# Index loaded from ScalarE's queue, gathers ahead of the weight additions, bias added last, adapter product behind each bank

**Profile.** The page is one execution under the profiler, slowest core; times in us unless marked ns, Lnnn a source line. Parts: engine busy times, 40 slices in busy tenths (PEclk is TensorE's granted clock), DMA queues, the critical chain, the costliest instruction groups (busy, mean ns, idle before and its releaser), DMA issues.

```text
span 189.2 us, 2290 instructions
## 1 busy us (share of the span) xinstructions
PE 177.6 (94%) x852; PEld 139.6 (74%) x852; DVE 116.1 (61%) x151; ACT 73.3 (39%) x99; POOL 24.4 (13%) x30
## 2 busy tenths in 40 slices
PE   7969993999999999999999999999999999999990
PEld 5747582768888887888866868868888888788870
DVE  3647984989999999950337209259992275520014
ACT  4215526730665859427402211390440735225000
POOL 1229560327003000000003020000000000000000
PEclk9999999699999999999999999999999999999998
DMA  6999990209101223597309700005000000502305
GB/s 179 301 356 391 384 362 27 107 5 288 49 0 23 88 86 141 210 261 269 148 0 278 280 0 0 0 3 222 2 0 0 3 0 0 222 0 98 129 0 222
DMA packets 12555, 24.28 MB, mean 128 GB/s; under 512 B 1536, under 2 KB 1536, under 8 KB 12544
## 3 DMA queue, kind: packets, MB, share of 16 engines
q1 hardware_dynamic: 11520, 20.98, 32.4%
q0 software_dynamic: 1024, 3.15, 4.9%
HBM read 15.74 MB, written 8.39 MB: 128 GB/s over the span
## 4 chain that ended last, share of the span: by engine, by line
PE 75%; DMA 9%; SPq 5%; ACT 3%; DVE 3%; issue 2%; POOL 1%; DVEq 0%; ACTq 0%
PE g L723 13%; PE g L727 13%; PE g L719 13%; PE h L719 10%; PE h L723 10%; PE h L727 10%; DMA w_raw<-w 5%; DMA b_raw<-lora_b,b_at 4%; SPq L211 3%; ACT fa L367 3%; PE h L778 2%; SPq L208 2%; PE h L771 2%; DVE fb L613 2%; PE g L771 1%
## 5 line engine op out<-in xcount | busy, mean ns | idle before, releaser
L334 ACT ACTIVATE x_hi<-x_sb 128x1024 fp32r<-128x1024 f32 (+1 forms) x32 | 30.3, 951 | 49.1 <-PE h L719 13.2
L509 DVE TENSOR_TENSOR x_lo<-x_sb,x_hi 128x1024 fp32r<-128x1024 f32 (+1 forms) x20 | 20.3, 1020 | 20.2 <-ACT x_hi L334 20.1
L719 PE MATMUL g<-x_hi,w_hi 128*128 128x512 f32 x96 | 30.6, 399 | 0.0
L727 PE MATMUL g<-x_hi,w_lo 128*128 128x512 f32 x96 | 30.1, 395 | 0.0
L719 PE MATMUL h<-x_hi,w_hi 128*128 128x512 f32 x64 | 22.0, 415 | 2.0 <-DVE w_hi L631 1.6
L509 DVE TENSOR_TENSOR x_over<-x_sb,x_hi 128x1024 fp32r<-128x1024 f32 x12 | 14.7, 1223 | 13.3 <-ACT x_hi L334 13.3
L719 PEld LDWEIGHTS g<-x_hi,w_hi 128*128 128x128 f32 x96 | 18.2, 191 | 4.6 <-issue 0.8
L727 PEld LDWEIGHTS g<-x_hi,w_lo 128*128 128x128 f32 x96 | 18.4, 192 | 3.9
L723 PE MATMUL g<-x_lo,w_hi 128*128 128x512 f32 x64 | 20.7, 399 | 0.0
L723 PE MATMUL h<-x_lo,w_hi 128*128 128x512 f32 x64 | 20.1, 390 | 0.0
L727 PE MATMUL h<-x_hi,w_lo 128*128 128x512 f32 x64 | 20.1, 389 | 0.0
(11 more groups left out here) (69 smaller groups left out, 238.2 us busy)
## 6 DMA issues: line engine op xcount, KB each, us to landing
x_sb<-x SPq DMA_DIRECT2D x32, 256.0 KB, 5.4
out<-fa SPq DMA_DIRECT2D x24, 256.0 KB, 2.3
w_raw<-w SPq DMA_DIRECT2D x16, 256.0 KB, 7.9
out<-fb SPq DMA_DIRECT2D x8, 256.0 KB, 2.2
a_raw<-lora_a,a_at POOLq DMA_INDIRECT x8, 4.7
b_raw<-lora_b,b_at POOLq DMA_INDIRECT x4, 6.1
idx_sb<-idx POOLq DMA_DIRECT2D x1, 4.0 KB, 7.7
bias_sb<-bias POOLq DMA_DIRECT2D x1, 4.0 KB, 7.0
```

The lines of the kernel that those rows point to most:

```text
L334: nc.scalar.activation(x_high(s, p, k), x_source(p, k), ACT.Copy).then_inc(x_hi_done[p], 1)
L509: nc.vector.tensor_tensor(x_low(s, p, k), x_source(p, k), x_high(s, p, k).bitcast(F32), ALU.subtract).then_inc(x_lo_done[p], 1)
L719: return nc.tensor.matmul(bank[j][:], w_high(p, k)[:, j * P:(j + 1) * P], x_high(s, p, k), start=start, stop=False, skip_group_check=p in ...
L727: return nc.tensor.matmul(bank[j][:], w_low(p, k)[:, j * P:(j + 1) * P], x_high(s, p, k), start=False, stop=(k == HALF - 1), skip_group_ch ...
```

**Old kernel.**

- time, median of 3 runs: 190.76 us (189.83 to 190.99)
- profiled execution: 191.0 us, span in the trace 189.2 us
- TensorE (PE): busy 177.6 us, 94% of the span, 852 matmuls
- VectorE (DVE): busy 116.1 us, 61%
- ScalarE (ACT): busy 73.3 us, 39%
- GpSimd (POOL): busy 24.4 us, 13%
- granted TensorE clock, mean: 0.987 of full speed
- DMA: 24.28 MB, mean 128 GB/s

**Computes.**

```
# x: (8, 256, 1024) f32, idx: (8,) one adapter of 32 for each sequence
base = einsum('bti,oi->bto', x, W) + b             # W: 1024 x 1024
h    = einsum('bti,bir->btr', x, lora_As[idx])     # rank 16
out  = x + base + einsum('btr,bro->bto', h, lora_Bs[idx]) * 2
```

**Modification.** The index is loaded by ScalarE's queue as its first instruction, where GpSimd had loaded it after the first tile of x; the bias is loaded by SyncE behind all the loads of the first super. GpSimd issues the first gather of B right after the two gathers of A, ahead of the additions of the identity to A11 and A22. The bias goes into the sum in VectorE's c11 instead of ScalarE's fh. In the first super ScalarE and VectorE make hs and the rows of B ahead of the sums S1 and T1. In A22T4 and S4B22 the low-rank matmul of a bank follows right behind the last matmul of that bank; and the first k of a product now does its last bank apart from the others.

```diff
@@ -227,6 +227,7 @@
                     load_x(0, B12, k)
             for k in range(HALF):
                 load_x(0, B22, k)
+            sp.dma_start(bias_sb[:], bias).then_inc(bias_loaded, 16)
 
             for s in range(SUPERS):
                 for j in range(HALF):
@@ -295,12 +296,9 @@
                 nc.gpsimd.tensor_tensor(b_raw[:, 0:HALF * P], b_raw[:, 0:HALF * P], b_raw[:, HALF * P:], ALU.subtract
                                         ).then_inc(b_diffed, 1)
 
-
-            pool.wait_ge(x_loaded[B21][0], 16)
-            pool.dma_start(idx_sb[:], idx.to_broadcast([P, BATCH])).then_inc(idx_loaded, 16)
-            pool.dma_start(bias_sb[:], bias).then_inc(bias_loaded, 16)
             pool.wait_ge(at_made, 3)
             gather_a(0, 0)
+            gather_b(0, 0)
             pool.wait_ge(ident_made, 1)
             for k in range(HALF):
                 pool.wait_ge(w_loaded[0][k], 16)
@@ -308,8 +306,6 @@
             for k in range(HALF):
                 pool.wait_ge(w_loaded[3][k], 16)
                 nc.gpsimd.tensor_tensor(diagonal(a22, k), diagonal(a22, k), ident[:], ALU.add).then_inc(a22_added, 1)
-                if k == 1:
-                    gather_b(0, 0)
             gather_a(0, 1)
             gather_b(0, 1)
 
@@ -372,8 +368,7 @@
                     act.wait_ge(h_done, 12 * s + j + 1)
                     if s >= 1:
                         act.wait_ge(fa_stored[j], s * 3 * 16)
-                    nc.scalar.activation(fa[:, j, :], h[j][:], ACT.Identity, bias=bias_sb[:, j:j + 1]
-                                         ).then_inc(h_read, 1)
+                    nc.scalar.activation(fa[:, j, :], h[j][:], ACT.Copy).then_inc(h_read, 1)
 
             def f2(s):
                 for j in range(HALF):
@@ -391,6 +386,7 @@
                     act.wait_ge(fa_stored[j], (s * 3 + 2) * 16)
                     biased(s, j, fa, 16 * s + 12 + j + 1, HALF + j)
 
+            act.dma_start(idx_sb[:], idx.to_broadcast([P, BATCH])).then_inc(idx_loaded, 16)
             for k in range(HALF):
                 act.wait_ge(x_loaded[B21][k], 16)
                 high_x(0, A12B21, k)
@@ -400,16 +396,15 @@
                 act.wait_ge(x_loaded[B11][k], 16)
                 high_x(0, A11B11, k)
             h_first(0, 0)
+            b_sign(0, 0)
+            hs_high(0, 0)
             act.wait_ge(s1_done, 1)
             high_w(S1T1, PAIRS[0])
-            b_sign(0, 0)
-            hs_high(0, 0)
             act.wait_ge(t1_done, 1)
             high_x(0, S1T1, PAIRS[0])
-            act.wait_ge(bias_loaded, 16)
-            fh(0)
             act.wait_ge(s1_done, 2)
             high_w(S1T1, PAIRS[1])
+            fh(0)
             act.wait_ge(t1_done, 2)
             high_x(0, S1T1, PAIRS[1])
             h_first(0, 1)
@@ -427,6 +422,7 @@
             high_x(0, S3T3, PAIRS[0])
             act.wait_ge(s3_done, 1)
             high_w(S3T3, PAIRS[0])
+            act.wait_ge(bias_loaded, 16)
             f2(0)
             act.wait_ge(t3_done, 2)
             high_x(0, S3T3, PAIRS[1])
@@ -598,7 +594,8 @@
                 for j in range(HALF):
                     dve.wait_ge(g_done, 16 * s + j + 1)
                     dve.wait_ge(h_read, 12 * s + j + 1)
-                    nc.vector.tensor_tensor(fa[:, j, :], g[j][:], fa[:, j, :], ALU.add).then_inc(g_read, 1)
+                    nc.vector.scalar_tensor_tensor(out=fa[:, j, :], in0=g[j][:], scalar=bias_sb[:, j:j + 1],
+                                                   in1=fa[:, j, :], op0=ALU.add, op1=ALU.add).then_inc(g_read, 1)
 
             def c22(s):
                 for j in range(HALF):
@@ -643,17 +640,19 @@
             for k in range(HALF):
                 low_w(A11B11, k)
                 low_x(0, A11B11, k)
+            add_h(0, 0)
+            split_b(0, 0)
+            hs_low(0, 0)
             make_s1(0)
-            add_h(0, 0)
             make_t1(0, 0)
-            hs_low(0, 0)
-            split_b(0, 0)
             make_s1(1)
+            low_x(0, S1T1, PAIRS[0])
+            low_w(S1T1, PAIRS[0])
             make_t1(0, 1)
-            for k in PAIRS:
-                low_x(0, S1T1, k)
-                low_w(S1T1, k)
+            low_w(S1T1, PAIRS[1])
+            dve.wait_ge(bias_loaded, 16)
             c11(0)
+            low_x(0, S1T1, PAIRS[1])
             add_h(0, 1)
             for i in range(2):
                 make_t2(0, i)
@@ -727,7 +726,17 @@
                 return nc.tensor.matmul(bank[j][:], w_low(p, k)[:, j * P:(j + 1) * P], x_high(s, p, k),
                                         start=False, stop=(k == HALF - 1), skip_group_check=p in ONTO)
 
-            def product(s, p, bank, js, free=None, again=False, more=False, done=None):
+            def low_rank(c, half, j, bank, done):
+                tile = half * HALF + j
+                nc.tensor.matmul(bank[j][:], b_rows[:, c, tile * P:(tile + 1) * P], hs[:, c, :],
+                                 start=False, stop=True, skip_group_check=True).then_inc(done, 1)
+
+            def low_rank_ready(s, c):
+                pe.wait_ge(hs_lo_done, ROWS * (2 * s + c + 1))
+                pe.wait_ge(b_split, 2 * s + c + 1)
+
+            def product(s, p, bank, js, free=None, again=False, more=False, done=None, adapter=None):
+
 
 
 
@@ -735,29 +744,31 @@
                     pe.wait_ge(x_hi_done[p], x_made(s, p, k))
                     if s == 0:
                         pe.wait_ge(w_hi_done[p], w_made(p, k))
-                    for j in js:
-                        if k == 0 and free is not None and free[1] + j + 1 > 0:
-                            pe.wait_ge(free[0], free[1] + j + 1)
-                        first = high(s, p, k, j, bank, start=(k == 0 and p not in ONTO))
-                        if j == js[0] and (k == 0 and not again and (s > 0 or p > 0) or k > 0 and not more):
-
-                            first.then_inc(ring_read, 1)
-                        if k == HALF - 1:
-                            pe.wait_ge(x_lo_done[p], x_made(s, p, k))
-                            high_low(s, p, k, j, bank)
-                            if s == 0:
-                                pe.wait_ge(w_lo_done[p], w_made(p, k))
-                            last = low_high(s, p, k, j, bank)
-                            if done is not None:
-                                last.then_inc(done, 1)
-                    if k < HALF - 1:
+                    if k == HALF - 1:
+                        groups = [(j,) for j in js]
+                    elif k == 0 and len(js) > 1:
+                        groups = [js[:-1], js[-1:]]
+                    else:
+                        groups = [js]
+                    for group in groups:
+                        for j in group:
+                            if k == 0 and free is not None and free[1] + j + 1 > 0:
+                                pe.wait_ge(free[0], free[1] + j + 1)
+                            first = high(s, p, k, j, bank, start=(k == 0 and p not in ONTO))
+                            if j == js[0] and (k == 0 and not again and (s > 0 or p > 0) or k > 0 and not more):
+
+                                first.then_inc(ring_read, 1)
                         pe.wait_ge(x_lo_done[p], x_made(s, p, k))
-                        for j in js:
+                        for j in group:
                             high_low(s, p, k, j, bank)
                         if s == 0:
                             pe.wait_ge(w_lo_done[p], w_made(p, k))
-                        for j in js:
-                            low_high(s, p, k, j, bank)
+                        for j in group:
+                            last = low_high(s, p, k, j, bank)
+                            if k == HALF - 1 and adapter is not None:
+                                low_rank(*adapter, j, bank, done)
+                            elif k == HALF - 1 and done is not None:
+                                last.then_inc(done, 1)
 
             def h_of(s, c):
                 for row in range(ROWS):
@@ -773,15 +784,6 @@
                                                 x_sb[:, quarter, k % HALF, tokens], start=(k < 4), stop=(k >= 4))
                 last.then_inc(hp_done, 1)
 
-            def low_rank(c, half, j, bank, done):
-                tile = half * HALF + j
-                nc.tensor.matmul(bank[j][:], b_rows[:, c, tile * P:(tile + 1) * P], hs[:, c, :],
-                                 start=False, stop=True, skip_group_check=True).then_inc(done, 1)
-
-            def low_rank_ready(s, c):
-                pe.wait_ge(hs_lo_done, ROWS * (2 * s + c + 1))
-                pe.wait_ge(b_split, 2 * s + c + 1)
-
             pe.wait_ge(warm_made, 1)
             for _ in range(WARM):
                 nc.tensor.matmul(g[3][:, 0:WARM_N], warm[:, 0:P], warm[:], start=True, stop=True)
@@ -814,12 +816,8 @@
                     low_rank(1, 1, j, h, h_done)
                 product(s, S3T3, g, every, free=(g_read, 16 * s + 4), done=g_done)
 
```

(8 more changed lines are left out.)

**After the run.** Faster: a run takes 4.4% less time than it did.

The changed kernel takes 181.76 us in the median (181.45 to 184.07) against 190.72 us: 0.956 of the time before, 95% interval 0.948 to 0.963. That is 9.0 us won, 2.2 us more than the point forecast, and inside the range. The profiled execution took 181.49 us, its span is 179.6 us; so the two spans differ by 9.6 us.

The account below looks back on a forecast made before the run. TensorE was taken to bound the kernel nearly everywhere; 1.57 + 3.19 + 1.7 + 1.2 = 7.7 us won, about 0.9 us taken back, gave 190.76 - 6.8 = 184.0 us, range 181.5 to 187.5 us.

Parts of the forecast that it names:

- The late gather: First gather of B, issued at 21.83 us: going out about 10 us earlier, it removes TensorE's wait of 3.19 us.
- the 1.7 us at the lower clock: After the 3.19 us wait, TensorE's clock is 0.75 over 6.8 us; about 1.7 us lost there falls away.
- The early index: Index asked for at 4.34 us: landing early, VectorE does not stand still and TensorE wins all 1.57 us.
- The end: Behind the last matmul: low-rank matmuls no longer in one burst, VectorE's last addition follows at once, 1.2 us won.
- The 0.9 us taken back: Deduction of about 0.9 us: gathers compete with A11 and B11 loads, second gather of A late, VectorE full 52-76 us.
- the three terms of the start: Early in the kernel: 1.57 us for the index, 3.19 us for the gather of B, 1.7 us for the clock.

**Why the prediction was right, and where its terms were off.**

The kernel became faster by 9.0 us (181.76 against 190.72 us); forecast were 184.0 us with a range of 181.5 to 187.5, so the time lies just inside its lower end. The main cause is the one with the largest terms in the forecast: TensorE no longer waits for the gathered factor B at its first low-rank product, where it had waited 3.19 us. With that gather put back alone 5.6 of the 9.0 us were gone.

- **The late gather.** The forecast said that the gather, issued at 21.83 us, would go out about 10 us earlier, and that the wait of 3.19 us and the 1.7 us at the lower clock behind it would go. It went out at 13.21 us, 8.6 us earlier, the wait is gone and the clock there is 1.00; from the first low-rank product to the second h_of TensorE takes 3.76 us instead of 5.44, 1.68 us less. With the gather alone put back behind the second addition to A22 the kernel took 187.33 us, 5.6 us more; with the early gather alone in the kernel before it took 186.83 us, 3.4 us less than the 190.24 us measured beside it. That the two differ the traces put down to VectorE, which in the new order makes the rows of B ahead of S1 and so is kept by the late gather too: from 18 to 29.5 us it was busy 4.63 us with the late gather and 11.19 us in the changed kernel, its addition c11 came 5.8 us later, and the span was 5.9 us longer.
- **The order of VectorE's work.** The early gather alone left 1.00 us of waiting; VectorE made T1 ahead of the rows of B. With ScalarE's and VectorE's old order put back alone in the changed kernel the wait was 0.62 us and the time 182.18 us, which the runs do not tell from 181.76. So the order adds little, and the forecast did not count it.
- **The early index.** The forecast gave it the 1.57 us that TensorE lost in the first product when VectorE stood still for the index, and took all of it as won there. The size came out (with the index on GpSimd's queue again 183.36 us, 1.6 us more, in intervals that overlap), but by another way, so that the agreement is luck. The wait is gone, but the early load delays the first tile of x from 4.06 to 5.57 us and the first matmul on x from 5.25 to 6.96 us: the first h_of starts at 18.05 us with the early index and at 18.00 us with the index on GpSimd's queue again. (That the trace of the kernel before has 19.41 us is mostly not the index: with the early gather alone in that kernel it was 18.27 us.) What reaches the end is VectorE's lead: with the late index its addition c11 starts at 35.85 instead of 34.26 us, and TensorE, 0.6 us late at the first low-rank product (28.84 against 28.21 us), is 1.6 us late at A22T4.
- **The end.** Forecast 1.2 us for the low-rank matmuls behind each bank; from the last matmul to the end of the span it is 3.2 us instead of 4.6, 1.4 us.
- **What the forecast left out.** The same placement also frees the banks earlier for the first product of the second super, whose first four matmuls had taken 2.04 us in place of about 0.9: 1.16 us by the trace. With the four low-rank matmuls put back in one burst behind each product this stretch was 1.1 us longer again and the end 1.4 us; the kernel took 185.07 us, of which about 1 us was a slow start (184.10 us with eight more warming matmuls, in a series in which the first product ran at full pace). What was missed: only the end was read, for a thing that happens once in each super.
- **The 0.9 us taken back.** They were charged for a contest of the early gathers with the loads, a late second gather of A and a full VectorE. Neither of the first two showed where it would have cost time: the second addition to A22 starts at 20.66 us, before at 20.69, and the second h_of does not wait. By the second h_of TensorE had won 6.63 us, about as much as the three terms of the start without the charge (6.46). VectorE stayed full from 52 to 76 us (23.97 of 24 us), but it had itself come forward, so TensorE kept its 23.92 of 24.

The sum by the traces is 6.6 us at the start, 1.2 us at the second super, 1.4 us at the end and 0.4 us elsewhere, 9.6 us in the spans (9.0 us in the medians). No run undid the bias in c11 or the last bank of the first k apart alone, so what these give stays open. The point, 2.2 us too high, was off by the 0.9 us charged, the 1.2 us left out and 0.2 us at the end. That the lower clock before (0.50 from 35 to 37 us) followed from the wait of 3.19 us was not shown by putting the wait back: with the late gather in the changed kernel TensorE waited 2.09 us and the clock stayed at 1.00.

**What to carry to other kernels.**

Follow a wait of the bound engine back to the instruction that issued the transfer: here a gather stood in a queue behind additions that waited for other loads, and moving it ahead of them won more than anything else. When an engine that feeds the bound one never rests, its lead is the thing to guard: a delay of it early in the kernel (1.6 us here) can come out at the end even where the bound engine does not seem to wait. Work that finishes all its outputs in one burst delays both whoever drains them and whoever writes the same banks next; look for the place once in each pass, not only at the end.

**What the runs showed of the hardware.**

The loads were slower while the 4 KB of the index were in flight beside them. Windows from 2 to 4 us, the last column GB/s, of the kernel before, the changed kernel and the changed kernel with the index on GpSimd's queue:

```profile
2.00:4.00 2.00, 2.00 (x11) 1.40 (x10) 0.94 (x5) 0.02 (x1) 0.00 (x0) 1.00 0.90 268
```

```profile
2.00:4.00 2.00, 2.00 (x11) 1.41 (x10) 0.94 (x5) 0.45 (x1) 0.00 (x0) 1.00 0.70 121
```

```profile
2.00:4.00 2.00, 2.00 (x11) 1.40 (x10) 0.95 (x5) 0.02 (x1) 0.00 (x0) 1.00 0.85 274
```

With the index in flight from ScalarE's queue the loads moved 121 GB/s (118 to 128 in the other four kernels that load it so), without it 268 and 274, and the first tile of x came 1.5 us later. From 6 to 10 us it is the other way round: with the index landed about 400 GB/s, with the index in flight from GpSimd's queue 289 to 343; by 14 us each kernel had moved 3.8 to 4.1 MB. The index goes to 128 partitions as 32 bytes each. The Trainium skill, DMA: Bandwidth & Descriptors, section Issuing engines are not separate DMA queues, says that transfers started by different engines run on the same 16 DMA engines and interleave; the 121 GB/s agree, for ScalarE's queue did not keep the index out of SyncE's way. Why so few bytes cost so much no run here shows.

TensorE's pace at the start differed between executions of the same beginning: behind an idle time of about 1.5 us after the warming matmuls the first matmuls on x came 0.23 us apart in the changed kernel and 0.43 us apart, half the pace, with the low-rank matmuls put back in bursts, which come much later. The late gather had the slow start too, the old order of S1 and T1 did not, though TensorE stood idle longer there (1.62 us against 1.51 with the bursts). With the bursts and eight more warming matmuls it was 0.23 us, but the idle time was still 1.44 us there, and the old order, measured beside it with 20 warming matmuls, had the same pace. Why the starts differed stays open.
